# Splitting the next inputs to be projected in the second group of heads instead of the fourth

## The edit

The copy to `xT_hi` moves from sub (3, 1) to sub (1, 1), the subtraction to `xT_lo` from sub (3, 3) to (1, 3). The load of `xT_raw` is issued one step earlier in SyncE's order: ahead of the second half of the next batch's stacks and of the shift rows of the third group, not behind them. The batch that projects these inputs is the same as before, and so are all the operations.

```diff
-SPLIT_X_AT, LOW_X_AT = (3, 1), (3, 3)
+SPLIT_X_AT, LOW_X_AT = (1, 1), (1, 3)
...
                 if last:
                     load_w(3)
                 if not last:
+                    sp.wait_ge(xT_lo_done, b + 2)
+                    sp.dma_start(xT_raw[:], xT[b + 2]).then_inc(xT_loaded, 16)
+                if not last:
                     load_stack(b + 1, 1 - par, 1)
                 load_shift(4 * b + 2, par, 0, 2)
                 if last:
                     load_w(4)
                     load_w(5)
-                if not last:
-                    sp.wait_ge(xT_lo_done, b + 2)
-                    sp.dma_start(xT_raw[:], xT[b + 2]).then_inc(xT_loaded, 16)
                 if b < Y_PIECES:
                     set_third_sum(b)
                 load_shift(4 * b + 3, par, 1, 3)
```

## The computation

```python
# x: (8, 512, 256); 16 heads of 16
qkv = x @ w_qkv
q, k, v = (qkv[:, :, 0], qkv[:, :, 1], qkv[:, :, 2])
q = q / scale
scores = jnp.einsum('bqhd,bkhd->bhqk', q, k)
scores = jnp.where(causal_mask[None, None], scores, NEG)
attn = jax.nn.softmax(scores, axis=-1)
out = jnp.einsum('bhqk,bkhd->bqhd', attn, v).reshape(b, s, HIDDEN)
return out @ w_out
# around it:
x = _layernorm(x + attention(x))
x = _layernorm(x + ffn(x))
```

## Baseline

| | before |
|---|---|
| time, median of 3 | 1069.26 us |
| the profiled execution's own time | 1067.47 us |
| its span | 1065.7 us |
| TensorE busy | 1003.0 us (94%) |
| VectorE busy | 804.4 us (75%) |
| ScalarE busy | 733.4 us (69%) |
| GpSimd busy | 738.8 us (69%) |
| chain that ended last, share of PE / DVE / ACT | 74% / 12% / 5% |
| xT_hi, ScalarE, x9 | 1039 ns each |
| xT_lo, VectorE, x7 in the batches | 1203 ns each |
| load of xT_raw, 512 KB, to landing | 4.5 us |

### Profiler output for the unedited kernel

One profiled execution on the slowest core, in us unless ns is written; L12 is line 12 of the kernel. 1 busy time (PEld: TensorE's weight loads), 2 busy tenths in 40 slices (PEclk: granted clock), 3 DMA queues, 4 the chain that ended last, 5 costly groups with the idle time before them and its releaser, 6 DMA issues.

```text
span 1065.7 us, 27931 instructions
## 1 busy us (share of the span) xinstructions
PE 1003.0 (94%) x7606; PEld 801.2 (75%) x7607; DVE 804.4 (75%) x2613; ACT 733.4 (69%) x1859; POOL 738.8 (69%) x668
## 2 busy tenths in 40 slices
PE   8899999999999998899889999999999999999996
PEld 4545555556565554459889999999999999999895
DVE  8776878888888888848867677777777777777674
ACT  4577566676666665667446688788788888888544
POOL 4234458888888888877745677777777777777553
PEclk9999999999999999999999999999999999999998
DMA  6634244555555555367878988778787888888793
GB/s 184 178 111 112 75 148 147 187 161 175 158 175 169 169 167 186 128 207 217 258 251 197 211 154 158 133 129 132 129 132 133 133 131 134 131 135 181 182 388 137
DMA packets 136716, 176.37 MB, mean 165 GB/s; under 512 B 19584, under 2 KB 113840, under 8 KB 136368
## 3 DMA queue, kind: packets, MB, share of 16 engines
q1 hardware_dynamic: 88016, 105.83, 33.5%
q0 software_dynamic: 39024, 54.29, 29.0%
q10 hardware_dynamic: 9584, 15.11, 5.0%
HBM read 73.68 MB, written 78.17 MB: 142 GB/s over the span
## 4 chain that ended last, share of the span: by engine, by line
PE 74%; DVE 12%; ACT 5%; issue 4%; SPq 2%; POOL 1%; DMA 1%; ACTq 0%; POOLq 0%; DVEq 0%
PE psum L1137 19%; PE psum L848 12%; PE psum L1164 7%; PE psum L893 5%; PE psum L1167 5%; PE psum L881 4%; PE psum L1120 4%; DVE rowmax L1654 4%; PE psum L862 4%; PE psum L1150 2%; PE psum L1090 2%; ACT probs L1268 2%; PE psum L1151 2%; PE psum L868 1%; PE psum L925 1%
## 5 line engine op out<-in xcount | busy, mean ns | idle before, releaser
L1268 ACT ACTIVATE probs<-psum 128x512 f32<-128x512 f32 (+2 forms) x384 | 186.6, 531 | 116.7 <-PE psum L881 113.9
L1654 DVE TENSOR_REDUCE rowmax<-psum 128x1 f32<-128x512 f32 (+3 forms) x352 | 212.4, 633 | 52.7 <-PE psum L868 49.7
L2212 POOL DMA_INDIRECT xs_d<-x1p,index x192 | 204.7, 1066 | 50.9 <-issue 41.4
L1137 PE MATMUL psum<-we_hi_lo,xb_hi 128*128 x828 | 207.2, 332 | 0.0
L2001 DVE TENSOR_TENSOR hb<-psum,hb 128x176 f32<-128x176 f32 x207 | 70.7, 341 | 96.5 <-ACT hb L1449 95.1
L2284 POOL DMA_INDIRECT x_d<-y_sb,tokens x69 | 107.8, 1563 | 48.5 <-issue 30.9
L2124 POOL TENSOR_SCALAR_AFFINE_SELECT probs<-probs 128x512 f32<-128x512 f32 x128 | 87.2, 682 | 76.8 <-ACT probs L1268 74.4
L1137 PEld LDWEIGHTS psum<-we_hi_lo,xb_hi 128*128 128x128 f32 x828 | 137.1, 188 | 2.9
L862 PE MATMUL psum<-stack_k,stack_q 96*128 96x256 bf16 (+3 forms) x512 | 127.7, 307 | 8.1 <-DVE rowmax L1654 2.5
L1137 PE MATMUL psum<-we_hi_lo,xb_lo 128*128 x414 | 133.8, 323 | 0.0
L2284 POOL DMA_INDIRECT z_d<-y_sb,tokens x69 | 107.8, 1563 | 37.1 <-issue 26.6
(11 more groups left out here) (234 smaller groups left out, 2602.5 us busy)
## 6 DMA issues: line engine op xcount, KB each, us to landing
xb<-xs_d SPq DMA_DIRECT2D x207, 138.0 KB
stack_q<-q_h SPq DMA_DIRECT2D x48, 128.0 KB
stack_k<-k_h SPq DMA_DIRECT2D x45, 128.0 KB
w_raw<-in_we SPq DMA_DIRECT2D x9, 608.0 KB, 4.4
xT_raw<-in_xT SPq DMA_DIRECT2D x9, 512.0 KB, 4.5
stack_q<-q_m SPq DMA_DIRECT2D x32, 128.0 KB
stack_k<-k_m SPq DMA_DIRECT2D x32, 128.0 KB
x_res<-in_x SPq DMA_DIRECT2D x8, 512.0 KB, 3.9
```

Of the source, the lines that this page charges most:

```text
L1137: last = nc.tensor.matmul(uv, (xb_hi, xb_lo)[a][k % 2][:, d, :], w_flat[:, bass.ds(at + b * W_COLS + d * UP, UP)], start=False, stop=d == ...
L1268: nc.scalar.activation(probs[kt][:, heads[0]:heads[0] + n, :], st[f % ST_BANKS][:, 0:n * width].rearrange("p (h t) -> p h t", h=n), ACT.Ex ...
L1654: nc.vector.reduce_max(rowmax[gpar][:, heads[0]:heads[0] + n, qt], src, AX.X).then_inc(sm_free, 1)
L2212: nc.gpsimd.indirect_dma_start(out=xs_d[:, :], out_offset=bass.IndirectOffsetOnAxis(ap=index[tp][:, n:n + 1], axis=0), in_=x1p[tp][:, n // ...
```

## Measured

Change in run time: +0.67%.

The changed kernel takes 1076.42 us (median of seven runs, 1073.72 to 1078.29), the kernel before in the same comparison 1068.07 us. The ratio is 1.0067, 95% interval 1.0055 to 1.0080: about 7 us slower by the ratio, 8.35 us between the two medians.

The account below looks back on a forecast made before the run. The limit in attention was taken to change from stretch to stretch. 1.7 lost less 1.1 regained made 0.6 us in each of six batches, 3.6 us, taken as 3: 1072.3 us, 8 in 10 between 1067.5 and 1077.0.

Parts of the forecast that it names:

- The cost in the second group: Second group, new places: ScalarE's 0.95 us plus VectorE's 1.13 less 0.31 idle delay TensorE by about 1.7 us a batch.
- No gain from taking the copy out of the fourth group: Fourth group: TensorE, busy with routing matmuls, does not wait for ScalarE's 1.04 us split, so its leaving returns nothing.
- The earlier load off the path: Load of the inputs: takes 4.5 us, is issued about 6 us before its reader, so it costs nothing.
- What the fourth group gives back: Fourth group, VectorE's gapless chain from logits to attention rows: nearly all of the subtraction's 1.13 us returns, about 1.1 a batch.
- The first batch: Left out of the sum, as was the last: only six batches have both the sums and an earlier batch's router.
- The rounding: Total loss of 3.6 us taken as 3 us, since the second group's two delays may overlap in part.
- the two delays: Second group: ScalarE's copy shifts exponentials and shift rows by about 0.95 us; VectorE's subtraction adds 1.13 us of work.
- the faster case at 1066 us: Delays overlap fully: second group costs 0.6 us, fourth returns 1.1, about 1066 us; faster by over 0.2% had 0.14.

## Looking back

### Why the prediction was right in direction and range, and too small by more than half

The prediction was 1072.3 us with a range of 1067.5 to 1077.0, slower; measured were 1076.42 us against 1068.07, ratio 1.0067. The size was off: 3 us were forecast and about 7 came, and the time lies 0.6 us inside the upper end of the range.

**The main cause.** ScalarE and VectorE have next to no idle time in the second group of heads at the places that the copy and the subtraction move to, and the change puts work of both there. The stretches are measured from one group's attention rows, written by VectorE, to the next group's. Across six batches the stretch that holds the new places grew by 9.62 us (1.60 a batch), the stretch that holds the old ones shrank by 3.26 us (0.54 a batch), and the first batch lost 2.35 - 0.80 = 1.55 us more. With ScalarE's copy alone moved the second group already lost 5.18 us, and with VectorE's subtraction moved as well and also left at its old place 9.35 us, for 1.0099 of the time before.

**The cost in the second group: right.** It was put at 0.95 us from ScalarE plus 1.13 from VectorE less 0.31 of idle time, 1.77, called about 1.7 us a batch. The first sum behind it, `x1p`, came 1.62 us later by the trace (8.55 to 10.17 us behind the first `t_hi` copy), the stretch grew by 1.60 on average. The idle time before `x1p` was used up, as said, and TensorE's wait for the normalized rows rose from 0.43 to 0.91 us. The prediction let the delay reach TensorE only there; it came at a row maximum first, 5.8 us earlier, with a wait of 0.44 us.

**No gain from taking the copy out of the fourth group: right.** With the copy alone moved that step fell by 0.07 us a batch.

**The earlier load off the path: right in six batches, not in the first.** With the load alone moved the ratio was 0.9996, and the two stretches of the old and new places were those of the kernel before to 0.02 us over six batches. In the first batch TensorE waited 1.03 us at the head of the third group, which it did not before the change, and lost 0.93 us up to the next attention rows. In the changed kernel, where TensorE comes later, that wait is 0.33 us.

**What the fourth group gives back: the step that failed.** It was put at 1.1 us a batch, nearly all of the subtraction, and it gave 0.54: 3.3 us in six batches where 6.6 were counted. The reading was that of a VectorE chain in which one link goes and the rest moves up. Up to the router's gate product it did: from `shift_l`, the last part of the shift rows, to `gate` the distance fell from 2.72 to 1.60 us. Then two things held it. The next row maximum now had to wait for TensorE's scores, which end at 250.31 (from `gate` to the reciprocal 1.50 us, not 1.21). And the bias addition moved up into GpSimd's mask and took 0.53 us, not 0.17 (from it to MAX8 0.68 us, not 0.31). 1.12 - 0.29 - 0.37 = 0.46 us for this batch behind `shift_l`; another 0.17 us came ahead of it. With the addition put ahead of the mask, TensorE's wait of 1.01 us went, that stretch gave 0.67 us a batch more, and the kernel took 1074.07 us where the changed one took 1076.35, with intervals that overlap. A part of the 0.67 is that the addition no longer stands between the reciprocal and MAX8 at all, and 2.44 of the 4.04 us went again in the next stretch, for a reason that stays open.

The Trainium skill, "SBUF — State Buffer", section "Who interferes with whom", says that a VectorE instruction with two SBUF inputs contends with a GpSimd instruction that reads SBUF. It also says that the order of issue decides who blocks. The trace after agrees with both: the addition has two SBUF inputs, and it ends 0.09 us behind the mask that started 0.20 us ahead of it. For the kernel before it agrees with the first alone: there the mask is the one that is longer, 0.72 us instead of 0.64, and the addition takes 0.17 us, though the mask's row starts 0.08 us ahead. So close together, the starts in the rows do not tell who comes first: with the addition moved one sub earlier, one batch has the mask 0.08 us ahead as well, and there the addition took 0.63 us.

**The first batch: left out, wrongly.** The sum counted six batches and took the first to be neutral. The stretch from the second `k_h` copy to its first attention rows went from 11.46 to 13.81 us; in a second run of the changed kernel, with full granted clock there (1.00 from 48 to 64 us), it took 13.94 us. It gave 0.80 back in its fourth group.

**The rounding: wrong way.** 3.6 us were cut to 3 because the two delays might overlap. They do not: with the copy already in the second group, the subtraction cost another 0.70 us a batch. That was also the condition of the faster case at 1066 us, which did not come.

Six batches at 1.60 - 0.54 make 6.4 us, and the first 1.55, less 0.46 in the step behind the second group: 7.5 us. The prediction missed 0.56 us a batch of it in the fourth group, and the first batch. How much of the first batch's 1.55 us is the copy, the subtraction or the load was not separated.

### What to carry to other kernels

A queue without idle time has two kinds of places: those where another engine is the limit, and those where the next engine is just ahead of it. Before work moves, read at the new place how long each of its engines goes on without a bracketed gap; here a copy cost 0.86 us a batch in a full stretch and nothing in a 3.46 us gap three subs later. And a link taken out of a chain is worth only the distance to the next thing that waits: ask when the inputs of the later links are ready, and what runs on GpSimd when they move up.

### What the runs showed of the hardware that was not expected

An addition of 128 x 64 elements took 0.17 us where GpSimd's mask started 0.08 us ahead of it, and 0.53 us where the mask started 0.20 us ahead. In the first case the mask was the longer by 0.08 us, in the second the addition by 0.36 us: a shift of 0.12 us went with a change of which engine is held up. No run here fixes where between the two the change lies.

The same mask took 1.74 to 1.98 us in batches 1 to 6 of the changed kernel, where its row starts 0.03 to 0.28 us ahead of VectorE's subtraction of 1.20 us, and 0.64 us in the kernel before in the batch shown. It cost nothing that a row shows, as no engine stood waiting for it in the batch shown. No run here has a stretch in which GpSimd is the limit and pays for it.

Starts of the kernel differ from run to run before anything that the change touches. The granted clock between 20 and 40 us was 0.83 in the trace before and 0.66 in the trace with the load alone moved (a longer part of the stretch at 1.2 GHz instead of 2.4), and the second `k_h` copy came at 47.68 and 49.48 us. Rows of the windows by stretch, before and then with the load alone moved (us, PE, PEld, DVE, ACT, POOL busy, granted clock, DMA share, GB/s):

```profile
20.00:40.00 20.00, 17.09 (x87) 8.56 (x88) 17.13 (x32) 6.42 (x15) 4.47 (x4) 0.83 0.78 218
```

```profile
20.00:40.00 20.00, 17.70 (x77) 8.48 (x78) 16.68 (x31) 4.68 (x12) 4.36 (x4) 0.66 0.79 216
```

That is why the steps between marks were compared and not the spans: the profiled run with the load alone moved took 1074.66 us, while the median of its ten was 1069.25.
